# A selective-scan block on eight cores: TensorE makes the scan input of five states in the last steps

## The chip, the cores and the metric

The kernel runs on all eight cores of one Trainium2 chip; each core takes two of the sixteen images and the cores exchange nothing. Five engines with instruction streams of their own work on each core: TensorE (matrix products and transposes, into PSUM), VectorE, ScalarE (activation functions, each reading a table set), GpSimd and SyncE (which here only issues transfers). They meet at semaphores. The metric is the device time of the slowest core in microseconds (us). A change of some 0.3% is about what the runs can tell from none.

## The reference

Per image, 128 channels of 64x64 pixels (L = 4096 tokens):

```python
h = silu(depthwise_conv3x3(conv1x1(x, fc1)) + dw_b)        # 256 channels
xi, z = split(conv1x1(h, in_proj)); xi = silu(xi)
xs = stack([xi, reversed(xi)])                             # two directions k
dt, B, C = split(einsum('bkcl,kdc->bkdl', xs, x_proj_w), [16, 32])
dt = softplus(einsum(dt, dt_proj_w) + dt_proj_b); A = -exp(A_log)
# scan over the tokens, 16 states per channel:
hs = hs * exp(dt_t * A) + (dt_t * x_t) * B_t;  y_t = sum_n hs[n] * C_t[n]
y = ys[0] + reversed(ys[1]) + Ds * xs                      # per direction
y = layernorm(y) * silu(z); y = conv1x1(y, out_proj)
y = layernorm(y); out = conv1x1(y, fc2) + x
```

All data are 32-bit floats.

## The kernel before

**Steps.** A core walks 32 steps: 2 images x 2 directions x 8 windows of 512 tokens; direction 0 forward (steps 0 to 7 and 16 to 23), direction 1 reverse (8 to 15 and 24 to 31). A step takes the 16 states n in turn, each for both halves a of the 256 channels (128 partitions each). The text calls the 16 turns of each engine's loop its slots.

**One state.** VectorE multiplies dt*x (held in PSUM, `dtx_bank`) by the row B_n broadcast over the partitions (`bc_rows`) into `u_bank[a]`, one PSUM bank per half (`make_u`, L1276), then runs the scan instruction over 512 tokens (L1283), half 1 first. ScalarE has made decay = exp(dt*A_n) in SBUF (`decays`, L1003) two slots ahead. GpSimd multiplies the states by C_n (`hc`, L1395), TensorE adds hc over n by transposing it into `y_bank` (`add_y`, L578), three slots later. Rings of four buffers hold decay, h and hc, so VectorE can be at most four states ahead of GpSimd.

**Exchanged states.** For some states the two operands of the scan swap places: GpSimd makes u for both halves in SBUF, in the buffer of the decay (L1382), and ScalarE writes the decay into the u banks (`swapped_decays`, L1023), each half as soon as the scan before has left the bank. VectorE then has only the two scans. Pairs (state, slot) say which states and after which slot of GpSimd; a slot above the state means the step before:

```python
EXCHANGED_EARLY = ((2, 15), (8, 4), (11, 8))        # steps 1 to 6
EXCHANGED = ((4, 0), (6, 3), (8, 5), (11, 8))       # other forward steps
EXCHANGED_POST = ((4, 0), (6, 3), (8, 5), (10, 7))  # reverse steps
```

**Around the scan.** The convolution, in_proj and silus of half windows run ahead of the scan (`UNITS`: an early and a late one in steps 0 to 6, a late one in steps 7 to 20, none in steps 21 to 31) and go to DRAM. SyncE's queue, in the order of the step, loads the next window's xi and the direction's weights (`load_window`), z and x, and stores results. For the next step TensorE makes the low ranks (`low_ranks`, L612), ScalarE copies them (`copy_low`, L955) and stores B and C to DRAM, whence they return broadcast (`load_bc`), two states a load; then dt is projected (`dt_proj`, L622), softplus is made of it on ScalarE, and GpSimd adds and multiplies dt and dt*x (L1367, L1377). In reverse steps (and the first two of the second image) finished windows are gated, normalized (`moments_out`, `inverse_root`, `normalize`), projected (`out_proj`, `turn1`, `turn2`, `fc2`) and stored (`finish_out`, L1038). Every engine's order is written out by slot in its `step` function; `pre_bank` and `post_bank` are the PSUM banks that these stages share.

Of the kernel before, what the change touches and what calls it, by code (L numbers as in the profile page):

```python
# [22 lines left out]
ALU = mybir.AluOpType  # L23
# [8 lines left out]
P = 128  # L32
# [27 lines left out]
AHEAD = 4  # L60
# [34 lines left out]
EXCHANGED = ((4, 0), (6, 3), (8, 5), (11, 8))  # L95
EXCHANGED_POST = ((4, 0), (6, 3), (8, 5), (10, 7))

# [47 lines left out]

def is_direct(q):

    return q < 2 * DIRECT
# [79 lines left out]
def build(nc, d):  # L228

    ctx = ExitStack()  # L230
    with ctx:
# [19 lines left out]
        split_rows = sb("split_rows", [SPLIT_ROWS, 2 * INNER])  # L251
# [19 lines left out]
        eps = sb("eps", [P, 1])  # L271

# [71 lines left out]

        s_first = sem("first_constants_loaded")
# [43 lines left out]
        s_fill = sem("dtx_in_psum")  # L389

# [182 lines left out]
        def _(pe):  # L573
# [175 lines left out]

            def project(st, n):  # L750

                if st.last:
                    return
                s1, par = st.s + 1, 1 - st.parity
                if n == (3 if st.first else 1):

                    if st.finish is not None:
                        pe.wait_ge(s_xia, st.finish + 1)
                    low_ranks(s1, par)
                first_dt = 5 if st.first else 3  # L760
                if n in (first_dt, first_dt + 1):
                    dt_proj(s1, n - first_dt)
# [136 lines left out]
        def _(act):  # L899
# [73 lines left out]
            def fill_dtx(s1, a):  # L973
# [3 lines left out]
                nc.scalar.copy(dtx_bank[a][:, :], dtx[:, a, :]).then_inc(s_fill, 1)  # L977

# [115 lines left out]
            def step(st):  # L1094

                s, par, nxt = st.s, st.parity, 1 - st.parity
                for n in range(STATES):
# [14 lines left out]
                    if n == 0 and st.finish is not None:  # L1112
                        nc.scalar.preload_act_table_set(SILU_SET)
                        silu_xi_z(st.finish)
                        nc.scalar.preload_act_table_set(LN_EXP_SET)
                    if n == (6 if st.first else 1) and not st.last:
                        copy_low(s + 1, nxt)
                    if n in ((7, 8) if st.first else (3, 4)) and not st.last:
                        dt_linear(s + 1, n - (7 if st.first else 3))
                    if st.first:  # L1120
# [8 lines left out]
                        if n == 5:  # L1129
# [365 lines left out]
```

## Time and profile before

| | |
|---|---|
| median of 3 runs (range) | 1876.08 us (1873.23 to 1878.48) |
| the profiled execution: time, span of its slowest core | 1880.91 us, 1879.1 us |
| spans of the eight cores | 1864.1 to 1879.1 us |
| busy: VectorE (DVE), GpSimd (POOL) | 1732.5 us (92%), 1693.6 us (90%) |
| busy: TensorE (PE), ScalarE (ACT) | 1494.7 us (80%), 1297.0 us (69%) |
| mean granted TensorE clock, the profiled core | 0.780 of full |

The profile is of one execution, on the slowest core. Busy time is a sum over stages with different limits. The granted clock is the share of TensorE's full 2.4 GHz; it has two levels there, 0.5 (1.2 GHz) and 1.0, and a value between them is a mixture. The trace gives each instruction's start and duration, and in brackets the idle time before it with what ended it; "x2" means two in a row, merged.

### The profile page before, as it was taken

To read this page: it belongs to the slowest core of one execution; us is meant where nothing else is said; L and a number is where in the kernel's file an instruction comes from. 1 tells how busy PE (TensorE), PEld (TensorE's weight loads), DVE (VectorE), ACT (ScalarE), POOL (GpSimd) and SP (SyncE) were. 2 spreads that over 40 slices of the span, in tenths; PEclk is the share of its full clock that TensorE was granted. 3 is DMA by queue.
4 is the path that set the end of the run, shared out by engine and by line. 5 is a ranking of instruction groups with operands and counts; after the bars stand their busy time and mean duration, and the time that the engine had idled before them with its cause. 6 is when DMAs were issued, how large, how long until landed. Compare 5 with 4: busy or idle time off the path is not lost.

```text
span 1879.1 us, 22740 instructions; the slowest of 8 cores (1864.1 to 1879.1 us)
## 1 busy us (share of the span) xinstructions
PE 1494.7 (80%) x7012; PEld 1128.9 (60%) x7012; DVE 1732.5 (92%) x2088; ACT 1297.0 (69%) x2191; POOL 1693.6 (90%) x854
## 2 busy tenths in 40 slices
PE   5999998888888998898877887776665777776675
PEld 4777776666666766676655665554444555454553
DVE  1769999999989999999999999999999999999991
ACT  1777878777667787877787767665555676666653
POOL 0378889999989999999999999999999999999992
PEclk9788779987677777778989877865666577877776
DMA  3656554666555555556556555554545455545431
GB/s 79 189 164 178 168 172 165 211 190 198 186 185 182 176 200 174 188 176 201 187 191 207 192 182 186 193 193 159 169 174 182 170 177 173 188 174 182 171 135 33
DMA packets 111646, 328.90 MB, mean 175 GB/s; under 512 B 44982, under 2 KB 62608, under 8 KB 78756
## 3 DMA queue, kind: packets, MB, share of 16 engines
q10 hardware_dynamic: 38912, 270.55, 41.9%
q1 hardware_dynamic: 72612, 56.90, 10.8%
q8 instruction: 55, 0.90, 0.2%
q14 instruction: 67, 0.55, 0.1%
HBM read 304.35 MB, written 23.07 MB: 174 GB/s over the span
## 4 chain that ended last, share of the span: by engine, by line
POOL 31%; issue 18%; PE 4%; ACT 2%; DMA 0%; DVE 0%; POOLq 0%; SPq 0%; ACTq 0%; DVEq 0%
POOL hc L1395 19%; POOL decay L1382 7%; POOL dt L1367 2%; PE y_bank L578 2%; POOL dtx L1377 1%; POOL rstd L1349 1%; POOL gated L1360 1%; DMA dt_b<-in_dt_b 0%; PE pre_bank L588 0%; PE pre_bank L612 0%; ACT o L1071 0%; ACT yt L1071 0%; DVE h L1283 0%; ACT decay L1003 0%; PE u_bank L675 0%
## 5 line engine op out<-in xcount | busy, mean ns | idle before, releaser
L1395 POOL TENSOR_TENSOR hc<-h,bc_rows 128x1024 f32<-128x1024 f32 x512 | 1201.6, 2360 | 139.8 <-DVE h L1283 116.6
L578 PE MATMUL y_bank<-ident,hc 128*128 128x128 f32 x4096 | 685.2, 325 | 230.5 <-POOL hc L1395 209.7
L1283 DVE TENSOR_TENSOR_SCAN h<-decay,carry,u_bank 128x512 f32<-128x512 f32 x684 | 836.1, 1266 | 12.1 <-ACT carry L1017 12.1
L578 PEld LDWEIGHTS y_bank<-ident,hc 128*128 128x128 f32 x4096 | 580.6, 168 | 409.1 <-POOL hc L1395 306.7
L1003 ACT ACTIVATE decay<-dt,A 128x512 f32<-128x512 f32 x788 | 521.3, 713 | 76.8 <-DVE h L1283 55.5
L1276 DVE TENSOR_TENSOR u_bank<-dtx_bank,bc_rows 128x512 f32<-128x512 f32 x788 | 502.0, 684 | 7.8 <-ACT dtx_bank L977 7.8
L1382 POOL TENSOR_TENSOR decay<-dtx,bc_rows 128x1024 f32<-128x1024 f32 x118 | 278.9, 2363 | 5.5 <-DMA bc_rows<-bc_scratch 5.5
L1283 DVE TENSOR_TENSOR_SCAN h<-u_bank,carry,decay 128x512 f32<-128x512 f32 x212 | 258.7, 1263 | 16.8 <-issue 14.7
L1023 ACT ACTIVATE u_bank<-dt,A 128x512 f32<-128x512 f32 x236 | 161.4, 689 | 142.3 <-DVE h L1283 141.2
L588 PE MATMUL post_bank<-x_halo,conv_w 128*128 128x256 f32 x504 | 139.3, 429 | 12.8 <-ACT xi L917 10.2
L588 PE MATMUL pre_bank<-x_halo,conv_w 128*128 128x256 f32 x504 | 140.8, 427 | 0.0
L1283 DVE TENSOR_TENSOR_SCAN h<-decay,u_bank 128x512 f32<-128x512 f32 x104 | 120.7, 1202 | 6.6 <-ACT carry L1017 6.0
L588 PEld LDWEIGHTS post_bank<-x_halo,conv_w 128*128 128x128 f32 x504 | 104.8, 218 | 29.4 <-issue 14.4
L612 PE MATMUL pre_bank<-xi,low_w 128*48 128x512 f32 x128 | 90.5, 848 | 39.4 <-ACT xi_out L917 15.1
L588 PEld LDWEIGHTS pre_bank<-x_halo,conv_w 128*128 128x128 f32 x504 | 104.1, 218 | 14.8
L985 ACT ACTIVATE dt_exp<-pre_bank,dt_b 128x512 f32<-128x512 f32 x63 | 43.3, 687 | 73.9 <-PE pre_bank L622 73.6
L622 PE MATMUL pre_bank<-low_rows,dt_w 16*128 16x512 f32 x126 | 89.9, 800 | 1.7 <-ACT dt_lin L986 1.4
L1377 POOL TENSOR_TENSOR dtx<-dt,xi 128x512 f32<-128x512 f32 x62 | 79.3, 1278 | 0.0
L1367 POOL TENSOR_TENSOR dt<-dt_exp,dt_lin 128x512 f32<-128x512 f32 x62 | 79.2, 1277 | 0.0
L675 PE MATMUL post_bank<-out_w,gated 128*128 128x256 f32 x232 | 73.8, 453 | 2.8 <-ACT o L1049 2.8
L977 ACT COPY dtx_bank<-dtx 128x512 f32<-128x512 f32 x64 | 36.4, 588 | 47.2 <-DVE u_bank L1276 28.5
L612 PEld LDWEIGHTS pre_bank<-xi,low_w 128*48 128x48 f32 x128 | 17.4, 160 | 81.0 <-issue 45.6
(153 smaller groups left out, 1522.3 us busy)
## 6 DMA issues: line engine op xcount, KB each, us to landing
bc_rows<-bc_scratch ACTq DMA_DIRECT2D x256, 1024.0 KB, 5.3
xi<-xi_scratch SPq DMA_DIRECT2D x24, 512.0 KB, 6.1
z_in<-z_scratch SPq DMA_DIRECT2D x16, 512.0 KB, 6.8
z_scratch<-z_out SPq DMA_DIRECT2D x29, 256.0 KB, 4.9
xi_scratch<-xi SPq DMA_DIRECT2D x16, 256.0 KB, 4.0
xi_scratch<-xi_out SPq DMA_DIRECT2D x16, 256.0 KB, 5.8
x_in<-in_x SPq DMA_DIRECT2D x16, 256.0 KB, 7.1
out<-result SPq DMA_DIRECT2D x16, 256.0 KB, 2.2
```

Of the source, the lines that this page charges most:

```text
L578: return mm(out, in_, ident[:, :], is_transpose=True, start=start, stop=True, skip_group_check=True)
L588: last = mm(out, conv_w[:, tap, a * P:(a + 1) * P], x_halo[par][:, dy:dy + ROWS, dx:dx + W], start=(tap == 0), stop=False)
L612: last = mm(pre_bank[0:LOW, :], low_w[:, c, :], xi[par][:, c, :], start=(c == 0), stop=(c == HALVES - 1))
L622: mm(pre_bank[:, :], dt_w[:, a * P:(a + 1) * P], low_rows[0:RANK, :], start=True, stop=True).then_inc(s_dtp, 1)
L1003: last = run(decay[:, n % RING, a, :], dt[s % 2][:, a, :], ACT.Exp, scale=A[:, s // WINS % DIRS, a, n:n + 1])
L1023: run(u_bank[a][:, :], dt[s % 2][:, a, :], ACT.Exp, scale=A[:, s // WINS % DIRS, a, n:n + 1]).then_inc(s_sdecay, 1)
L1276: V.tensor_tensor(u_bank[a][:, :], dtx_bank[a][:, :], bc_rows[:, n % C_RING, 0, :], ALU.mult).then_inc(done, 1)
L1283: V.tensor_tensor_scan(h[:, n % RING, a, way], rows[0], rows[1], 0.0 if st.fresh else carry[:, n, a:a + 1], ALU.mult, ALU.add).then_inc(do ...
L1367: G.tensor_tensor(dt[par][:, a, :], dt_exp[:, a, :], dt_lin[:, a, :], ALU.add).then_inc(s_dt, 1)
L1377: G.tensor_tensor(dtx[:, a, :], dt[par][:, a, :], xi[par][:, a, :], ALU.mult).then_inc(s_dtx, 1)
L1382: G.tensor_tensor(decay[:, n % RING, :, :], dtx[:, :, :], bc_rows[:, n % C_RING, 0, :].rearrange("p (a n) -> p a n", a=1).broadcast_to((P, ...
L1395: G.tensor_tensor(hc[:, n % RING, :, :], h[:, n % RING, :, :], bc_rows[:, n % C_RING, 1, :].rearrange("p (a n) -> p a n", a=1).broadcast_t ...
```

## The change

In the steps without a convolution unit (21 to 31) one state, 3, is exchanged instead of four, and u of states 5, 7, 9, 11 and 13 is made by TensorE. For these, TensorE transposes the step's dt*x once (`turn_dtx`, slot 1), ScalarE copies it to SBUF (`copy_turned`); GpSimd multiplies the identity by the row B_n, giving four 128x128 diagonal blocks (`make_diagonal`, three slots ahead of the state, alternating in two buffers that the convolution units used); and TensorE multiplies the transposed blocks by them into `u_bank` (`diagonal_u`), each half when the scan before has left the bank. VectorE has only the scans there. In forward steps outside these, state 12 is exchanged instead of 11. The low ranks of the next step move from TensorE's slot 1 to 2 in the rebuilt steps. ScalarE's order changes in all steps: `finish_out` and `affine1` stand ahead of the other work of their slots, `moments_out` comes one slot earlier, `copy_low` goes from slot 1 to the end of slot 2, the silus of the unit before go to a later place in slot 0, the late unit's hidden silu from slot 13 to 14 in steps 1 to 6, and two groups of silus of step 0 come earlier.

```diff
-EXCHANGED = ((4, 0), (6, 3), (8, 5), (11, 8))
+EXCHANGED = ((4, 0), (6, 3), (8, 5), (12, 8))
+EXCHANGED_ALONE = ((3, 15),)
+EXCHANGED_POST_ALONE = ((3, 15),)
+DIAGONAL_ALONE = ((5, 2), (7, 4), (9, 6), (11, 8), (13, 10))
+DIAGONAL_POST_ALONE = ((5, 2), (7, 4), (9, 6), (11, 8), (13, 10))
...
+            def turn_dtx(s):
+                pe.wait_ge(s_dtx, HALVES * (s + 1))
+                wait(pe, s_g, HALVES * windows_gated_before(s))
+                wait(pe, s_res, windows_finished_before(s))
+                for a, bank in enumerate((pre_bank, post_bank)):
+                    for j in range(BLOCKS):
+                        last = turn(bank[:, j * P:(j + 1) * P], dtx[:, a, j * P:(j + 1) * P], start=True)
+                    last.then_inc(s_turn, 1)
...
+            def diagonal_u(s, n, a):
+                count = s * STATES + n
+                if a == 1:
+                    pe.wait_ge(s_turned, HALVES * turned_before(s + 1))
...
+                        pe.wait_ge(s_diag, diagonals_before(count) - scalar_diagonals_before(count) + 1)
+                pe.wait_ge((s_h, s_h1)[a], count)
+                for j in range(BLOCKS):
+                    last = mm(u_bank[a][:, j * P:(j + 1) * P], dtx_t[:, j, a * P:(a + 1) * P],
+                              diagonal_at(diagonals_before(count))[:, j, :], start=True, stop=True)
+                last.then_inc((s_pu0, s_pu1)[a], 1)
...
                 for n in range(STATES):
-                    after_sums = st.early is None and n in (3, 4)
+                    if is_diagonal(s, n):
+                        for a in (1, 0):
+                            diagonal_u(s, n, a)
+                    after_sums = st.early is None and n in (3, 4, 5)
...
+            def copy_turned(s):
+                for a, bank in enumerate((pre_bank, post_bank)):
+                    act.wait_ge(s_turn, HALVES * turned_before(s) + a + 1)
...
+                    nc.scalar.copy(dtx_t[:, :, a * P:(a + 1) * P],
+                                   bank[:, :].rearrange("p (j n) -> p j n", j=BLOCKS)).then_inc(s_turned, 1)
...
-                    if n == (6 if st.first else 1) and not st.last:
-                        copy_low(s + 1, nxt)
...
+                    if n == (6 if st.first else 2 if diagonals(s) else 2) and not st.last:
+                        copy_low(s + 1, nxt)
...
+                    if st.post2 and n == FINISH_SLOT:
+                        finish_out(st.p2)
+                    if st.post1 and n in (13, 14):
+                        affine1(st.p1, n - 13)
                     if n == 2 and st.keep_y0:
...
-                        if n == 8:
+                        if n == 7:
                             moments_out(1, st.p2)
...
-                        if n == 10:
+                        if n == 9:
                             moments_out(0, st.p1)
...
-                    if not is_swapped(s, n):
+                    if not is_swapped(s, n) and not is_diagonal(s, n):
                         wait(dve, s_h1, count)
                         make_u(n, 1, s_u1)
...
+                    elif is_diagonal(s, n):
+                        dve.wait_ge(s_pu1, diagonals_before(count + 1))
...
+            def make_diagonal(s, n):
+                pool.wait_ge(s_bc[n // 2 % C_PAIRS], 16 * (2 * s + n // C_RING + 1))
+                wait(pool, s_pu0, diagonals_before(count) - 1)
...
+                G.tensor_tensor(diagonal_at(diagonals_before(count)),
+                                bc_rows[:, n % C_RING, 0, :].rearrange("p (j n) -> p j n", j=BLOCKS),
+                                ident.rearrange("p (j n) -> p j n", j=1).broadcast_to((P, BLOCKS, P)),
+                                ALU.mult).then_inc(s_diag, 1)
...
+                    for s1, n1 in diagonal_after(st.s, n):
+                        make_diagonal(s1, n1)
                     for s1, n1 in made_after(st.s, n):
                         make_u(s1, n1)
```

Code for diagonals made by ScalarE (`keep_b`, `scalar_diagonal`) comes with the diff, but its lists of states are empty.

## Rows read from the trace of the kernel before

**Rows 1.** Stretches: steps 1 to 20, 21, 23, 24, 26, 30; length, busy by engine, TensorE clock.

```profile
130.93:1234.54 1103.61, 948.06 (x4601) 724.62 (x4599) 1070.53 (x1262) 837.43 (x1389) 1049.03 (x521) 0.82 0.57 186
...
core 4: us, PE busy (x) PEld busy (x) DVE busy (x) ACT busy (x) POOL busy (x), PEclk, DMA share, GB/s
...
1234.54:1287.20 52.66, 34.58 (x137) 24.96 (x138) 52.07 (x57) 32.62 (x58) 51.75 (x25) 0.60 0.54 185
...
1339.39:1391.47 52.08, 33.57 (x137) 24.29 (x136) 51.96 (x57) 28.31 (x44) 51.10 (x25) 0.57 0.53 174
1391.47:1443.93 52.46, 32.66 (x155) 22.73 (x153) 50.14 (x57) 30.09 (x52) 51.55 (x25) 0.70 0.51 185
...
1497.62:1553.36 55.74, 39.47 (x193) 28.81 (x192) 55.31 (x74) 37.77 (x71) 55.45 (x31) 0.78 0.54 182
...
1722.58:1778.96 56.38, 39.84 (x196) 29.15 (x195) 55.42 (x74) 38.55 (x72) 56.09 (x31) 0.77 0.47 169
```

**Rows 2.** VectorE in order of time, step 27: start, duration, line, operation.

```profile
1570.38 1.27 DVE L1276 TENSOR_TENSOR u_bank<-dtx_bank,bc_rows 128x512 f32<-128x512 f32 x2
1571.56 2.44 DVE L1283 TENSOR_TENSOR_SCAN h<-decay,carry,u_bank 128x512 f32<-128x512 f32 x2
1573.94 2.46 DVE L1283 TENSOR_TENSOR_SCAN h<-u_bank,carry,decay 128x512 f32<-128x512 f32 x2
```

**Rows 3.** GpSimd in order of time, step 27.

```profile
1580.73 4.67 POOL L1395 TENSOR_TENSOR hc<-h,bc_rows 128x1024 f32<-128x1024 f32 x2
1585.37 2.35 POOL L1382 TENSOR_TENSOR decay<-dtx,bc_rows 128x1024 f32<-128x1024 f32 x1
1587.69 1.01 POOL L1349 TENSOR_TENSOR rstd<-var_eps,minus_half 128x4 f32<-128x4 f32 x1
...
1588.99 4.67 POOL L1395 TENSOR_TENSOR hc<-h,bc_rows 128x1024 f32<-128x1024 f32 x2
1593.61 1.28 POOL L1367 TENSOR_TENSOR dt<-dt_exp,dt_lin 128x512 f32<-128x512 f32 x1
1594.85 2.37 POOL L1395 TENSOR_TENSOR hc<-h,bc_rows 128x1024 f32<-128x1024 f32 x1
```

**Rows 4.** TensorE in order of time, steps 19, 22 and 27.

```profile
1177.20 1.09 PE L578 MATMUL y_bank<-ident,hc 128*128 128x128 f32 x8 [1.76 <-POOL hc L1395]
1178.13 1.89 PE L601 MATMUL post_bank<-hidden,in_w 128*128 128x256 f32 x8
...
1316.64 1.97 PE L578 MATMUL y_bank<-ident,hc 128*128 128x128 f32 x8 [0.35 <-POOL hc L1395]
1318.95 1.71 PE L578 MATMUL y_bank<-ident,hc 128*128 128x128 f32 x8 [0.34 <-POOL hc L1395]
...
1585.45 1.58 PE L578 MATMUL y_bank<-ident,hc 128*128 128x128 f32 x8 [0.36 <-POOL hc L1395]
```

**Rows 5.** Stretches of 2 us in steps 19 and 22; columns as in Rows 1.

```profile
1160.20:1162.20 2.00, 2.00 (x13) 1.75 (x12) 2.00 (x3) 0.94 (x2) 2.00 (x2) 1.00 0.81 270
...
1297.20:1299.20 2.00, 2.00 (x9) 1.64 (x8) 2.00 (x4) 0.07 (x1) 1.96 (x1) 0.50 0.00 0
...
1319.20:1321.20 2.00, 1.47 (x8) 1.23 (x7) 2.00 (x3) 0.97 (x2) 2.00 (x2) 0.73 0.68 254
```

**Rows 6.** In order of time: ScalarE, TensorE, VectorE around steps 12, 13 and 17.

```profile
780.15 2.06 ACT L1071 ACTIVATE yt<-yt,shift,rstd 128x256 f32<-128x256 f32 x4
782.12 0.67 ACT L1038 ACTIVATE result<-post_bank,fc_b 128x512 f32<-128x512 f32 x1
...
795.85 3.62 PE L612 MATMUL pre_bank<-xi,low_w 128*48 128x512 f32 x4 [5.49 <-DMA dt_b<-in_dt_b]
...
809.15 2.46 DVE L1283 TENSOR_TENSOR_SCAN h<-u_bank,carry,decay 128x512 f32<-128x512 f32 x2 [3.06 <-issue]
...
1036.92 2.46 DVE L1283 TENSOR_TENSOR_SCAN h<-u_bank,carry,decay 128x512 f32<-128x512 f32 x2 [2.46 <-issue]
```

**Rows 7.** ScalarE and VectorE in order of time, step 2.

```profile
190.40 0.58 ACT L955 COPY low_rows<-pre_bank 48x512 f32<-48x512 f32 x1 [0.22 <-PE pre_bank L612]
...
193.96 2.46 DVE L1283 TENSOR_TENSOR_SCAN h<-u_bank,carry,decay 128x512 f32<-128x512 f32 x2 [0.65 <-issue]
```

More of the change, by code:

```diff
@@ L750, in project @@
             def project(st, n):
-                if st.last:
-                    return
                 s1, par = st.s + 1, 1 - st.parity
-                if n == (3 if st.first else 1):
+                turned = len(diagonals(st.s)) > 0
+                if n == 6 and not st.last and diagonals_by_scalar(s1):
+                    turn_b(s1)
+                if n == 1 and turned:
                     if st.finish is not None:
                         pe.wait_ge(s_xia, st.finish + 1)
-                    low_ranks(s1, par)
@@ L760, in project @@
-                first_dt = 5 if st.first else 3
-                if n in (first_dt, first_dt + 1):
-                    dt_proj(s1, n - first_dt)
+                        pe.wait_ge(s_za, st.finish + 1)
+                    turn_dtx(st.s)
+                if n == (3 if st.first else 2 if turned else 1):
+                    wait(pe, s_bturned, b_turned_before(st.s + 1))
+                    if turned:
+                        pe.wait_ge(s_turned, HALVES * turned_before(st.s + 1))
+                    if st.finish is not None:
+                        pe.wait_ge(s_xia, st.finish + 1)
+                    if not st.last:
+                        low_ranks(s1, par)
@@ L764, in step @@
+                dt_slots = (5, 6) if st.first else (3, 4) if not turned else (3, 5) if st.late is None else (3, 4)
+                if n in dt_slots and not st.last:
+                    dt_proj(s1, dt_slots.index(n))
             def step(st):
@@ L1111, in step @@
                             load_bc(s + 1, nxt, m - STATES // 2)
[L1112 to L1115, printed above, removed]
[L1116 to L1119 removed]
+                    if n in ((7, 8) if st.first else (4, 5) if diagonals(s) else (3, 4)) and not st.last:
+                        dt_linear(s + 1, n - (7 if st.first else 4 if diagonals(s) else 3))
                     if st.first:
@@ L1135, in step @@
                             nc.scalar.preload_act_table_set(LN_EXP_SET)
+                    if n == 6 + 1 and not st.last and diagonals_by_scalar(s + 1):
+                        keep_b(s + 1)
+                    for state, slot in diagonals_by_scalar(s):
+                        if n == slot:
+                            scalar_diagonal(s, state)
                     if made_ahead(s, n + 3):
@@ L1158, in step @@
                         total_y(s, st.p1)
-                    if n == (9 if st.first else 5) and not st.last:
+                    if n == (9 if st.first else 6 if diagonals(s) else 5) and not st.last:
                         dt_softplus(s + 1)
+                    if n == 0 and st.finish is not None:
+                        nc.scalar.preload_act_table_set(SILU_SET)
+                        silu_xi_z(st.finish)
+                        nc.scalar.preload_act_table_set(LN_EXP_SET)
                     if n == 15 and not st.last:
```

113 lines of the change are left out of this document (103 added, 10 removed).

## The prediction

> **What bounds the kernel now.** I read the span cut at the start of each step first. In the eleven steps that the change rebuilds, 21 to 31, two engines share the bound [rows 1]. Steps 21 to 23 (forward direction, no output work) take 52.1 to 52.7 us, with VectorE busy 52.0 and GpSimd 51.1 to 51.8: VectorE sets the pace, GpSimd is one us behind. Steps 26 to 30 (reverse direction, with the two norms, the gates and the projections) take 55.7 to 56.4 us, GpSimd busy 55.5 to 56.1, VectorE 55.3 to 55.4: GpSimd is the bound. ScalarE (28 to 39) and TensorE (33 to 40) have room, at a granted TensorE clock of 0.57 to 0.78.
>
> Then each engine in order of time, for pitches, start to start, since neighbouring instructions overlap a little. VectorE [rows 2]: a pair of u products 1.18 us, a pair of scans 2.38 (2.36 in most states). A plain state costs 3.54, an exchanged one 2.36. So a forward step with four exchanged states is 16 x 2.36 + 12 x 1.18 = 51.9, which is what rows 1 show. GpSimd [rows 3]: hc 2.32, a full u for an exchanged state 2.32, one dt or dtx product of 128x512 1.24, an inverse root with its shift 1.30. A forward step is 16 x 2.32 + 4 x 2.32 + 4 x 1.24 = 51.4; a reverse one adds two gates (128x512, 1.24 each) and two inverse roots: 56.4. That too is the measured step.
>
> **The change, VectorE.** One state is exchanged instead of four, five have u made by TensorE: six states without a u pair instead of four. Saved: 2 x 1.18 = 2.36 us per step. New floors: 49.5 forward, 53.0 reverse (55.4 less 2.36).
>
> **GpSimd.** It loses three full u products (6.96) and gains five diagonals. The trace has no such product; 128x512 by a broadcast operand. Nearest row: the 128x512 products at 1.24, and hc shows that a broadcast operand costs nothing visible beyond its size; upper bound 2.32, a 128x1024 product; below 1.24 nothing speaks for it. I take 1.24: 6.2. Net gain 0.76 per step: floors 50.6 forward, 55.6 reverse. So the change moves forward steps from a VectorE bound to a balance, and reverse steps stay on GpSimd, with 0.76 of the 2.36 showing.
>
> **TensorE.** Per diagonal state two groups of four f32 products of 128 columns, each after a scan frees its u bank. In the trace an f32 product appears as two records, so a group is eight records of 128 columns, as the eight transposes of one half-state's hc are: 1.09 us at full clock, 1.97 at half [rows 4]. Upper bound: eight records of 256 columns, 1.89 at full clock (1178.13); lower: half of the transposes, 0.55. I take 1.09 and 1.97. The group for half 1 runs while VectorE scans half 0 of the state before. Start to start, a scan lasts 1.18, and ends 0.09 later in its record; with 0.05 us from release to start at each end (the transposes at 1585.45 follow the hc that ends at 1585.40 as closely [rows 3, 4]), the next scan of half 1 can begin 1.27 + 0.1 + 1.09 = 2.46 after the last one began, against 2.36 without the dependence: a stall of 0.1 us per diagonal state at full clock. At half clock half 1 is 0.98 late (1.27 + 0.1 + 1.97), and half 0's group can only begin when half 1's is through, at 3.3, and takes some 1.7 queued: scan 0 begins at 5.1 instead of 3.54, 1.55 late per state.
>
> Which clock? In step 22 TensorE is at 0.50 around state 3, though busy throughout (1297.20); it rises only near 1320, after groups of transposes close together [rows 4, 5]. In the diagonal stretch (states 5 to 13) one pair of states, 5.9 us, holds two transposed states (2 x 1.97 at half clock) and two groups (2 x 1.97): 7.9 us of work in 5.9. TensorE then never pauses, and where step 19's conv fills it the clock is 1.00 [rows 5]; at that level the work is 4.4 of 5.9, and with pauses like the 1.76 ahead of 1177.20 the trace shows groups still at 1.09 [rows 4]. I take the first diagonal state at half clock, the other four at full: 1.55 + 0.4 = 1.95 per step. One page of the Trainium skill speaks against this: "TensorE: Matmul & The Clock Gate", Part 4, PE-mode transpose, says that transposes do not count as the engine's activity in the way matmuls do. This trace disagrees: the groups at 1316.64 and 1318.95, with nothing between them, are transposes, and the clock rose there. By that rule the stretch would hold only half the counted work and could stay slow, which is the first rival.
>
> The cover of the stalls: forward, VectorE's 49.5 + 1.95 = 51.45 passes GpSimd's 50.6 and sets the step; reverse, 53.0 + 1.95 = 55.0 stays under 55.6.
>
> Also on TensorE: eight transposes of dtx at slot 1 (two groups, 2 us at half clock) before low_ranks, which moves from slot 1 to 2. Behind them wait the y transposes of the step before; hc needs those only four states later, so they lie in TensorE's 12 to 18 idle us. **ScalarE** gains two copies of 128x512 out of PSUM (at most 0.67 each, as the result's copy [rows 6]); its exchanged decays become plain ones. It has 18 us a step to spare [rows 1]. If ScalarE were late here, dt_linear and with it the next decays would come late; dt is needed only at GpSimd's slot 9.
>
> **ScalarE's order, all steps.** Four things move. (1) finish_out goes ahead of normalize in slot 12. Step 12 makes its result at 782.12 behind 2.06 us of normalize; SyncE's queue (step's order: store_out, then load_window) stores it and only then loads the next xi and the direction's weights; in step 13 TensorE waits 5.49 us for the last of them, and VectorE 3.06 at state 4 [rows 6]. Step 17 loses 2.46 the same way. 2 us earlier returns about 2 us in each: 4.0. Elsewhere these loads land in time and it is worth nothing. (2) copy_low goes from slot 1 to the end of slot 2, so that the exchanged decays of state 2 no longer stand behind it: steps 1 to 6 lose 0.3 to 2.4 us there; in step 2 copy_low at 190.40 ends 0.7 before VectorE's gap [rows 7]. Later in the same step TensorE's conv is the pace of the first three, so I count 2.0 in all. TensorE's dt_proj waits for copy_low, but has conv or y work ahead of it. (3) The moments go a slot earlier, behind statistics that VectorE has made by then; (4) state 12 for 11 in forward steps, more slack for the same work. Both: 0. Step 0's silus: 0, within 2 either way, since TensorE is its pace.
>
> **The sum.** Steps 21 to 23: 3 x 52.3 to 3 x 51.45: -2.5. Step 24, 52.5 to GpSimd's 50.6 plus 0.3 of friction: -1.6. Step 25, bound by GpSimd as they are: -0.8. Steps 26 to 30: 5 x 0.76 = -3.8. Step 31, without the next step's dt, is VectorE's: -0.4 (2.36 less 1.95). Together -9.1. ScalarE's order -6.0. In all -15: the profiled execution, 1880.9 us around a span of 1879.1, goes to 1866; the median of the runs, 1876.1, is 4.8 below it and goes to **1861**.
>
> **Rivals.** *TensorE stays at half clock* and all five states stall. Forward 49.5 + 7.75 = 57.2, four steps, +4.8 each; reverse 53.0 + 6.2 (the statistics at state 7 cover one) = 59.2, seven steps, +3: +40, less 6: about 1910. It decides from about the second slow state a forward step on, and the fourth of a reverse one. For it: the 0.57 to 0.60 of steps 21 to 23. Against: the extra work itself. *The diagonal costs more than 1.39 on GpSimd* (6.96 / 5): no gain in reverse steps; at 2.32 each step gains 4.6 there, about 1910 again. Against: 128x512 products all cost 1.24. *The time is hidden or eaten*: two slow states a step forward, the reverse 0.76 lost to waits of a GpSimd that now needs TensorE's y transposes and products in one queue, late loads that come late anyway: -3 to 0, 1873 to 1876. For it: in states 3 to 7 of a reverse step TensorE's one queue also holds the output projection, y0 and skip. *The order is worth more*: VectorE's gaps in steps 1 to 20 add up to 33 us (1103.6 less 1070.5 [rows 1]); with a third of them or more instead of 6: 1845 to 1854.
>
> **Chances.** Forecast 0.50 (1854 to 1868), more 0.17, hidden 0.20, half clock 0.08, dear diagonal 0.05. A change of 0.3% (5.6 us) is about what can be told from none. Faster: 0.50 + 0.17 + 0.01 = 0.68; same: the hidden case, 0.20, and a little of the next two, 0.22; slower 0.10. Range, leaving 0.1 above and below: 1845 to 1877.
>
> **What would show it.** VectorE's u products fall by 11 x 2 x 2 = 44 and GpSimd's u from 118 to 85; diagonals near 1.25 us; steps 26 to 30 near 55.6; steps 21 to 23 near 51.5 with one stall at state 5; TensorE's clock in steps 21 to 25 at 0.75 or more. A clock still near 0.6, scans that wait 1 us for TensorE at every diagonal, or diagonals above 1.39 would make the prediction wrong; so would a new wait of ScalarE in the first 20 steps.

## The result and the profile after

The changed kernel is slower: median 1895.7 us (1881.7 to 1906.8, 17 runs) against 1876.5 (1870.7 to 1883.9, 17 runs) of the kernel before in the same session, ratio 1.0083, 95% interval 1.0060 to 1.0106. The prediction, 1861 us, had the sign wrong. The profiled execution of the changed kernel took 1899.5 us around a span of 1897.7 on core 4. The seven executions of the changed kernel in which every core's mean granted clock was 0.877 or more took 1881.7 to 1889.6 us (median 1882.8) and the other ten, of which one is left out of the ratio as slow, 1895.1 to 1906.8, so with no core's clock lowered the loss is about 6 us.

First the same stretches as in [rows 1], on core 4 (columns as there).

```profile
core 4: us, PE busy (x) PEld busy (x) DVE busy (x) ACT busy (x) POOL busy (x), PEclk, DMA share, GB/s
...
1231.06:1287.25 56.19, 41.29 (x239) 34.98 (x240) 50.31 (x53) 33.55 (x61) 52.21 (x28) 0.82 0.52 185
1343.47:1398.76 55.29, 36.05 (x220) 29.76 (x219) 50.12 (x53) 28.64 (x45) 50.21 (x27) 0.83 0.47 162
...
1509.18:1565.24 56.06, 45.96 (x286) 37.87 (x285) 53.33 (x69) 39.08 (x73) 55.77 (x33) 0.90 0.53 183
...
1739.79:1798.51 58.72, 48.14 (x289) 39.15 (x288) 53.33 (x69) 39.00 (x73) 56.53 (x33) 0.88 0.46 167
```

VectorE's work fell as planned: 50.3 busy in step 21 where it was 52.1, 53.3 in step 30 where it was 55.4 [rows 1]. But no engine fills the step now: step 21 takes 56.2 us with VectorE at 50.3 and GpSimd at 52.2. Before, the busiest engine was as long as the step. So this is waiting time, not work. Cut at the step starts, as medians over the eight cores: steps 0 to 20 went from 1163.4 to 1155.0 us, steps 21 to 30 from 543.8 to 565.4. (In the latter cores 0 to 5 took 555.1 to 567.5 at a granted clock of 0.86 to 0.87, cores 6 and 7 574 at 0.82 and 0.83.)

Who waits for whom stands in the page's groups (busy, mean ns, idle time just before, releaser):

```profile
L1478 DVE TENSOR_TENSOR_SCAN h<-decay,carry,u_bank 128x512 f32<-128x512 f32 x744 | 909.7, 1263 | 58.7 <-PE u_bank L893 41.2
...
L1471 DVE TENSOR_TENSOR u_bank<-dtx_bank,bc_rows 128x512 f32<-128x512 f32 x744 | 472.7, 681 | 2.5 <-ACT dtx_bank L1138 2.5
L1595 POOL TENSOR_TENSOR decay<-dtx,bc_rows 128x1024 f32<-128x1024 f32 x85 | 201.5, 2371 | 3.0 <-DMA bc_rows<-bc_scratch 3.0
```

The scans stand 41.2 us behind TensorE's new products (line 893). The u products fell to 744 (44 fewer) and GpSimd's full u to 85, both as predicted. The next fence takes TensorE alone, over steps 21 to 30, its transposes of hc:

```profile
L691 PE MATMUL y_bank<-ident,hc 128*128 128x128 f32 x1280 | 191.4, 303 | 84.1 <-POOL hc L1608 35.7 <-ACT y L1347 25.8 <-ACT yt L1219 22.6
```

So TensorE itself stands 48.4 us behind ScalarE's copy of the previous step's sums (y or yt: "the y copy" below). In the same stretch of the kernel before it stood 7.8 us there. One forward step, 22, starting at 1287.25, shows the whole chain: ScalarE, then TensorE, GpSimd's diagonal for state 5, VectorE.

```profile
1295.64 0.69 ACT L1211 ACTIVATE u_bank<-dt,A 128x512 f32<-128x512 f32 x1 [1.03 <-DVE h L1478]
1296.81 0.69 ACT L1211 ACTIVATE u_bank<-dt,A 128x512 f32<-128x512 f32 x1 [0.48 <-DVE h L1478]
1297.44 1.00 ACT L1347 COPY y<-y_bank 128x1024 f32<-128x1024 f32 x1
1298.34 0.57 ACT L1116 COPY low_rows<-pre_bank 48x512 f32<-48x512 f32 x1
...
1289.58 1.09 PE L691 MATMUL y_bank<-ident,hc 128*128 128x128 f32 x8
1298.59 1.94 PE L691 MATMUL y_bank<-ident,hc 128*128 128x128 f32 x8 [7.91 <-ACT y L1347]
1300.45 2.07 PE L735 MATMUL pre_bank<-low_rows,dt_w 16*128 16x512 f32 x2
1302.45 1.97 PE L691 MATMUL y_bank<-ident,hc 128*128 128x128 f32 x8
1304.22 3.62 PE L893 MATMUL u_bank<-z_out,dtx_t 128*128 128x128 f32 x16
...
1299.15 1.27 POOL L1586 TENSOR_TENSOR z_out<-bc_rows,ident 128x512 f32<-128x512 f32 x1
...
1306.17 1.28 DVE L1478 TENSOR_TENSOR_SCAN h<-decay,carry,u_bank 128x512 f32<-128x512 f32 x1 [3.51 <-PE u_bank L893]
1307.88 1.28 DVE L1478 TENSOR_TENSOR_SCAN h<-decay,carry,u_bank 128x512 f32<-128x512 f32 x1 [0.43 <-PE u_bank L893]
```

ScalarE's slot 2 holds the exchanged decays of state 3 ahead of the y copy, and these need state 2's scan: they end at 1297.5. The y copy's input was complete at 1290.7, where TensorE's last transposes end. It is read at 1297.44, 10.2 us into the step; in the kernel before it came 5.9 us into steps 21 to 24 and 6.9 into steps 26 to 30 (medians). TensorE meanwhile stands idle 7.91 us, and its granted clock falls in that pause (columns as above):

```profile
1292.00:1294.00 2.00, 0.00 (x0) 0.00 (x0) 2.00 (x4) 0.73 (x2) 1.89 (x2) 1.00 0.73 299
1296.00:1298.00 2.00, 0.00 (x0) 0.00 (x0) 2.00 (x3) 1.52 (x3) 1.15 (x1) 0.50 0.00 0
1300.00:1302.00 2.00, 2.00 (x5) 0.62 (x3) 2.00 (x3) 1.22 (x2) 2.00 (x2) 0.50 0.67 254
```

When it may go on, three groups stand in its queue ahead of the products of state 5, and all run at half clock (1.94 to 2.07 each, where 1289.58 still shows 1.09). The diagonal was ready at 1300.4; the products end at 1307.8.

The same queue at either clock, in reverse steps of the same execution: core 4, step 27, and core 3, step 28. In both the y copy is 10.18 us into the step.

```profile
1576.57 1.06 PE L691 MATMUL y_bank<-ident,hc 128*128 128x128 f32 x8 [3.18 <-ACT yt L1219]
1577.57 1.78 PE L735 MATMUL pre_bank<-low_rows,dt_w 16*128 16x512 f32 x2
1581.89 1.91 PE L788 MATMUL post_bank<-out_w,gated 128*128 128x256 f32 x4
1583.81 2.39 PE L893 MATMUL u_bank<-xi_out,dtx_t 128*128 128x128 f32 x16
```

```profile
1610.11 1.06 PE L691 MATMUL y_bank<-ident,hc 128*128 128x128 f32 x8 [1.69 <-ACT yt L1219]
1611.11 1.12 PE L735 MATMUL pre_bank<-low_rows,dt_w 16*128 16x512 f32 x2
1613.52 1.03 PE L788 MATMUL post_bank<-out_w,gated 128*128 128x256 f32 x4
1615.61 2.02 PE L893 MATMUL u_bank<-z_out,dtx_t 128*128 128x128 f32 x16 [0.95 <-POOL z_out L1586]
```

On core 4 the products come 7.2 us after the y copy lets TensorE go, and step 27 takes 58.4 us. On core 3 they come after 5.5, of which 0.95 is a wait for GpSimd's diagonal, and step 28 takes 55.3. Forward steps (21 to 23) take 54.6 to 56.5 us in the changed kernel, but for two of 24 at 51.2 and 51.5. Reverse ones (26 to 30) are spread from 55.3 to 58.7, with 60.7 to 61.5 on cores 6 and 7.

### The profile page after: what moved, and what is told of

Its sections match the earlier page's. It is cut to its first block, busy times and chain, and to the rows that moved or that the text cites. A ratio compares the mean times of both kernels' runs of the same rounds, so it can differ in the third digit from the quotient of the medians.

```text
span 1897.7 us, 24876 instructions; the slowest of 8 cores (1869.2 to 1897.7 us)
## 1 busy us (share of the span) xinstructions
PE 1512.3 (80%) x7980; PEld 1192.0 (63%) x7980; DVE 1710.2 (90%) x2044; ACT 1306.9 (69%) x2213; POOL 1686.5 (89%) x876
## 4 chain that ended last, share of the span: by engine, by line
POOL 15%; issue 13%; PE 10%; DVE 9%; ACT 2%; DMA 1%; DVEq 0%; ACTq 0%; POOLq 0%
POOL hc L1608 10%; DVE h L1478 6%; PE u_bank L893 4%; PE y_bank L691 3%; DVE u_bank L1471 2%; POOL decay L1595 2%; PE pre_bank L735 1%; POOL dtx L1578 1%; POOL dt L1567 1%; DMA bc_rows<-bc_scratch 1%; POOL rstd L1549 1%; POOL xi_out L1586 1%; PE post_bank L788 1%; POOL gated L1560 1%; ACT decay L1191 0%
## 5 line engine op out<-in xcount | busy, mean ns | idle before, releaser
L1478 DVE TENSOR_TENSOR_SCAN h<-decay,carry,u_bank 128x512 f32<-128x512 f32 x744 | 909.7, 1263 | 58.7 <-PE u_bank L893 41.2
L691 PE MATMUL y_bank<-ident,hc 128*128 128x128 f32 x4096 | 611.6, 302 | 190.5 <-POOL hc L1608 130.2
L691 PEld LDWEIGHTS y_bank<-ident,hc 128*128 128x128 f32 x4096 | 528.7, 156 | 326.4 <-POOL hc L1608 205.0
L1595 POOL TENSOR_TENSOR decay<-dtx,bc_rows 128x1024 f32<-128x1024 f32 x85 | 201.5, 2371 | 3.0 <-DMA bc_rows<-bc_scratch 3.0
L1211 ACT ACTIVATE u_bank<-dt,A 128x512 f32<-128x512 f32 x170 | 116.8, 690 | 115.5 <-DVE h L1478 115.2
L1478 DVE TENSOR_TENSOR_SCAN h<-u_bank,carry,decay 128x512 f32<-128x512 f32 x152 | 185.1, 1259 | 8.4 <-issue 6.4
L725 PE MATMUL pre_bank<-xi,low_w 128*48 128x512 f32 x128 | 73.7, 706 | 34.5 <-ACT xi_out L1077 28.3
L893 PE MATMUL u_bank<-xi_out,dtx_t 128*128 128x128 f32 x448 | 67.0, 307 | 28.2 <-DVE h L1478 28.2
L893 PE MATMUL u_bank<-z_out,dtx_t 128*128 128x128 f32 x432 | 67.4, 318 | 26.9 <-DVE h L1478 26.0
L893 PEld LDWEIGHTS u_bank<-xi_out,dtx_t 128*128 128x128 f32 x448 | 62.6, 218 | 35.4 <-issue 33.0
L893 PEld LDWEIGHTS u_bank<-z_out,dtx_t 128*128 128x128 f32 x432 | 63.0, 227 | 34.0 <-issue 32.4
```

The costliest lines, as they stand in the source:

```text
L691: return mm(out, in_, ident[:, :], is_transpose=True, start=start, stop=True, skip_group_check=True)
L725: last = mm(pre_bank[0:LOW, :], low_w[:, c, :], xi[par][:, c, :], start=(c == 0), stop=(c == HALVES - 1))
L893: last = mm(u_bank[a][:, j * P:(j + 1) * P], dtx_t[:, j, a * P:(a + 1) * P], diagonal_at(diagonals_before(count))[:, j, :], start=True, st ...
L1211: run(u_bank[a][:, :], dt[s % 2][:, a, :], ACT.Exp, scale=A[:, s // WINS % DIRS, a, n:n + 1]).then_inc(s_sdecay, 1)
L1478: V.tensor_tensor_scan(h[:, n % RING, a, way], rows[0], rows[1], 0.0 if st.fresh else carry[:, n, a:a + 1], ALU.mult, ALU.add).then_inc(do ...
L1595: G.tensor_tensor(decay[:, n % RING, :, :], dtx[:, :, :], bc_rows[:, n % C_RING, 0, :].rearrange("p (a n) -> p a n", a=1).broadcast_to((P, ...
```

## Experiments

**The order of ScalarE without the diagonals**, run twice:

```diff
-EXCHANGED_ALONE = ((3, 15),)
+EXCHANGED_ALONE = EXCHANGED
...
-DIAGONAL_ALONE = ((5, 2), (7, 4), (9, 6), (11, 8), (13, 10))
+DIAGONAL_ALONE = ()
```

(and the same for the reverse tables.) Expected:

> Edit: the rebuilt steps go back to four exchanged states (with 12 for 11 in forward ones) and no diagonals; ScalarE's new order stays in all steps. The trace has steps 0 to 20 about 10 us shorter in the changed kernel on the cores at the higher clock. If that is ScalarE's order and the rest of the loss is the rebuilt steps': steps 21 to 30 back at 543 to 545 us, the whole -8 to -10 us, -0.5%. If the gain of the first steps were chance, or if it is given back later: within 0.2% of the kernel before.

> The new order of ScalarE alone once more, beside the two: steps 21 to 30 at 543 to 544.5, ratio 0.993 to 0.997. If the diagonals at full clock are worth anything, the two above come out below this by 0.1 to 0.4 per cent; if not, this stays the fastest.

Measured: ratio 0.9948 (0.9926 to 0.9969), and 0.9914 (0.9897 to 0.9931) beside other runs of the kernel before, the second better than was expected. Steps 21 to 30 stay at 543.8 us; the gain is nearly all ahead of them: step 0 goes from 64.6 to 60.8, steps 1 to 6 from 324.5 to 320.0, steps 12 to 17 from 342.2 to 341.1 (medians). So the diagonals with one exchanged state cost 1.3 to 1.7% by themselves, and the order hides part of it. A third of the gain comes from a place that I had put at nothing: at the end of step 0 VectorE's wait for the filled dtx bank falls from between 5.7 and 6.6 us to 1.2 on every core. The change has four silus in slot 3 there that stood in slot 5, and the next step's dt work follows behind them; that this is the cause was not tried by itself.

**The y copy first.** In slot 2 of the rebuilt steps ScalarE takes the y copy ahead of everything else:

```diff
 for n in range(STATES):
+    if n == 2 and diagonals(s) and st.post1:
+        total_y(s, st.p1)
     if n + 2 < STATES:
...
-    if n == 2 and st.post1:
+    if n == 2 and not diagonals(s) and st.post1:
         total_y(s, st.p1)
```

(the forward steps' copy into y0 likewise.)

> Edit: in the eleven rebuilt steps ScalarE's copy of the y bank (y0 or total y, slot 2) stands ahead of the decays of states 4 and 5 and of the exchanged decays of state 3; all else as changed. Theory 1 (order): the changed kernel loses because TensorE's queue waits for this copy, 10.2 us into the step instead of 4.7, behind decays that wait for the scan of state 2; then two y additions and a dt projection stand ahead of the first diagonal state. Then the wait at state 5 (3.0 to 4.6 us in most steps) falls under 1.5, forward steps go from 55 to 56 to 52 to 53, reverse ones from 58.5 to about 56, and the whole goes from +0.8% to about -0.5% of the kernel before. Theory 2 (clock): TensorE is at half clock when the first diagonal state comes, whatever stands ahead; then state 5 still waits 1.5 to 3 us, steps stay at 54 or more, and the whole stays within +0.3 to +0.8%.

Measured: ratio 1.0019 (0.9997 to 1.0041). The copy comes at 4.5 us forward and 6.4 reverse; the wait at state 5 falls from 3.57 to 1.42 forward and from 2.96 to 0.34 reverse (medians; from here on "forward" takes in steps 21 to 24, those without output work though 24 is of the other direction, and "reverse" steps 26 to 30). Forward steps still take 54.5 and reverse ones 57.2 (56.9 on cores 4 to 7, whose clock was the higher here). In the reverse ones another wait took its place: in step 28 of core 6 (from 1594.52) the exchanged decays now stand behind the y copy and two states' plain decays. ScalarE, then VectorE:

```profile
1602.01 1.01 ACT L1219 COPY yt<-y_bank 128x1024 f32<-128x1024 f32 x1 [3.97 <-PE y_bank L691]
...
1602.91 2.56 ACT L1191 ACTIVATE decay<-dt,A 128x512 f32<-128x512 f32 x4
1605.38 1.29 ACT L1211 ACTIVATE u_bank<-dt,A 128x512 f32<-128x512 f32 x2
...
1606.15 2.46 DVE L1484 TENSOR_TENSOR_SCAN h<-u_bank,carry,decay 128x512 f32<-128x512 f32 x2 [2.10 <-issue]
```

**No exchanged state**, so that nothing on ScalarE stands ahead of the y copy for long:

```diff
-EXCHANGED_ALONE = ((3, 15),)
+EXCHANGED_ALONE = ()
```

> Edit: no state is exchanged in the rebuilt steps (state 3 is plain); five diagonals as before. Theory 1 (order): nothing on ScalarE waits for state 2's scans any more, the y copy comes some 5 us earlier in forward steps, and the wait at state 5 goes to under 1.5; VectorE pays 1.18 us for the u pair, GpSimd is relieved of 2.32: forward steps 51.5 to 52.5, reverse 55 to 56, the whole about -0.7%. Theory 2 (clock): the wait at state 5 stays at 1.5 to 3 us, steps of 54 forward, the whole at about +0.3%. Theory 3 (GpSimd's load is what counts): reverse steps fall by 2.3 us and forward ones do not fall.

Measured: ratio 1.0081 (1.0054 to 1.0107). The copy comes at 5.1 and 6.4 us and the wait at state 5 falls to 1.5 in both directions, the stall that I had predicted for half clock; its products take 3.75 us there. VectorE's idle time in steps 21 to 30 falls from 48.3 to 34.5 us, but the plain u pair of state 3 costs 1.18 a step, 11.8 in all, and the steps take 565.0, as long as the changed kernel's 565.4. So the early copy takes away the queue's part of the wait and leaves the half clock's, and the run gains nothing.

**The dt projections after the first diagonal state.** TensorE issues them at slots 5 and 6, ScalarE's use of them follows two slots later:

```diff
-dt_slots = (5, 6) if st.first else (3, 4) if not turned else (3, 5) if st.late is None else (3, 4)
+dt_slots = (5, 6) if st.first else (3, 4) if not turned else (5, 6) if st.late is None else (3, 4)
```

> Edit: in the rebuilt steps the two dt projections go from TensorE's slots 3 and 5 to 5 and 6, behind the first diagonal state, with ScalarE's parts of dt two slots later. Theory 1 (order): the copy of y is as late as before, but 1 to 2 us of queue (the first projection) are gone ahead of state 5: the wait there goes from 3.5 to about 1.5 to 2.5 in forward steps and from 3 to 1 to 2 in reverse ones, the whole to about +0.2%. Theory 2 (clock): with less work ahead of it TensorE is no warmer, the products of state 5 take 3.6 us as often as now, and the whole stays at +0.6 to +0.8%.

Measured: ratio 1.0083 (1.0056 to 1.0110; four runs). Forward steps fall to 52.9, wait at state 5 1.30. Reverse ones rise to 60.8, and the wait is at state 7 now, 4.91 us: there TensorE waits 2.19 us for ScalarE's dt_lin before the second projection, and the skip, y0 and state 7's products stand behind. The wait goes wherever TensorE's queue holds something late.

**Copy of the low ranks and y copy ahead of the exchanged decays, state 5's decays behind them:**

```diff
+if n == 2 and diagonals(s) and not st.last:
+    copy_low(s + 1, nxt)
+if n == 2 and diagonals(s) and st.post1:
+    total_y(s, st.p1)
-if made_ahead(s, n + 3):
+if not (n == 2 and diagonals(s)) and made_ahead(s, n + 3):
     decays(s, n + 3)
 if is_swapped(s, n + 1):
     swapped_decays(s, n + 1)
+if n == 2 and diagonals(s) and made_ahead(s, n + 3):
+    decays(s, n + 3)
```

(the forward steps' copy into y0 likewise; both copies are taken out of their later places.)

> Edit: in slot 2 of the rebuilt steps ScalarE takes the copy of the low ranks, then the y copy, then the exchanged decays of state 3, and the decays of state 5 last. Theory 1 (queue): the y copy comes at about 3.5 us forward and 7.5 reverse, the exchanged decays of state 3 are not delayed by it (they wait for the scan of state 2 until 8.4), the scan of state 3 no longer waits the 2.1 us seen with the y copy ahead of everything; the wait at state 5 falls to 1.0 to 1.5 (half clock) or 0.1 to 0.9 (full clock). Steps 52 to 53.5 forward, 55.4 to 56.5 reverse, steps 21 to 30 543 to 550, ratio 0.995 to 0.999. Theory 2 (what was left with the y copy first is the half clock and VectorE's and GpSimd's mutual waits, not the exchanged decays): reverse steps stay at 56 to 58.7, ratio 1.001 to 1.003.

Measured: ratio 0.9985 (0.9959 to 1.0011), steps 21 to 30 548.7, forward 52.8, reverse 56.2, no wait at state 3. Against the changed kernel that is 1% back, by order alone. The wait at state 5 is left at 1.34 and 0.73. Forward that is the half clock's part (products of 3.60 us). In reverse steps the products take 2.19, and ahead of them TensorE stands 2.3 us for GpSimd's diagonal in 38 of 40 steps: what is left there is another wait, for a diagonal whose turn on GpSimd comes behind a gate and hc.

**Four diagonals, state 5 plain**, alone and with the order just told:

```diff
-DIAGONAL_ALONE = ((5, 2), (7, 4), (9, 6), (11, 8), (13, 10))
+DIAGONAL_ALONE = ((7, 4), (9, 6), (11, 8), (13, 10))
```

> Edit: state 5 is plain again, four diagonal states are left (7, 9, 11, 13); ScalarE's order as in the changed kernel. VectorE's floors rise by 1.18 to 50.7 and 54.2, GpSimd's fall by 1.24 to 49.4 and 54.1. Theory 1 (the first diagonal state waits for the queue that is behind the y copy of the same step): state 7 is due 5.9 us later, when that queue is through, so no state waits more than 1.5 us: steps 51.5 to 52.5 forward, 55.2 to 56 reverse, steps 21 to 30 540 to 546, ratio 0.994 to 0.997. Theory 2 (the first diagonal state of a step is slow by itself, wherever it stands, because TensorE comes to it at half clock): the wait of 3 to 4 us moves to state 7; steps 54.5 to 55 and 57.5, ratio 1.003 to 1.005.

> Both edits: copy of the low ranks and y copy ahead of the exchanged decays in slot 2 of the rebuilt steps, and state 5 plain. If the waits have the queue behind the y copy as their cause, either edit takes them away and together they leave the floors: 50.7 plus 0.6 to 1.4 forward, 54.2 plus 1 reverse, steps 21 to 30 536 to 541, ratio 0.991 to 0.994, faster than the order alone (0.9948). If half clock at the products is the cause, 1.3 to 1.5 a step and more remain: 52 to 53 and 55.7 to 56.5, steps 21 to 30 543 to 548, ratio 0.995 to 0.998, no better than the order alone.

Measured: 0.9958 (0.9939 to 0.9978) with steps 21 to 30 at 548.5, and 0.9976 (0.9955 to 0.9997) with 551.2. State 7 waits 1.67 forward in the one, 1.49 in the other, and nothing in reverse steps: the wait of 3 to 3.6 us did not move with the first diagonal state, so it belonged to the queue. But both expected sums were too low. Together the edits do no better than either alone: there the products of state 7 take 3.75 us in forward steps, half clock, where with the late y copy they take 2.24 (medians). Once the queue is gone, the products at half clock are what is left, and an earlier y copy doesn't help there.

**Keeping TensorE busy while it waits.** ScalarE's order stays as in the changed kernel. TensorE repeats the low-rank product, the same values into the same bank, ahead of the transposes that wait for the y copy:

```diff
 if n == 0:
+    if turned_again(st):
+        low_again(st.s + 1, 1 - st.parity, 1 if st.k == 1 else 3)
     if left == 0:
         pe.wait_ge(s_y0, st.kept_before + 1)
```

(`turned_again` is true in the rebuilt steps but the last. ScalarE's copy of the low ranks now waits for the last pass.)

> Edit: in the rebuilt steps 21 to 30 TensorE repeats the low-rank product (the same values into the same bank, three more passes in forward steps, one more in reverse ones) just before the transposes that wait for ScalarE's y copy, so that it does not stand idle there; ScalarE's order stays as in the changed kernel, the y copy at 10.2 us. Theory 1 (the clock that TensorE falls to while it waits for the y copy makes the queue behind it too long): with the queue at full clock the products of state 5 begin at about 14.4 us forward and 16.8 reverse, the wait at state 5 falls from 3.5 to 0.1 and from 3.0 to 0.9; steps 51.5 to 52 forward, 55.5 to 56.3 reverse, steps 21 to 30 about 542 us instead of 567, ratio about 0.995. Theory 2 (the late y copy alone makes the wait, the clock is beside the point): no change, waits of 3 to 4 us, steps 55 to 56.5 and 57.5 to 58.7, ratio 1.008; if the extra passes delay the copy of the low ranks, up to 1.012.

Measured: ratio 0.9968 (0.9941 to 0.9996), steps 21 to 30 547.4: 18 us come back with the y copy still at 10.2. Forward steps take 53.6 where 51.5 to 52 was expected: in step 22 of core 0 states 4, 7 and 11 still wait 0.7 to 1.1 us each. The 0.84 left at state 5 of reverse steps is again the diagonal's, in 27 of 40. TensorE in step 22 (from 1264.07, three passes) and in step 24 (from 1370.05, one pass, as in the reverse steps), core 0:

```profile
1270.71 5.35 PE L737 MATMUL pre_bank<-xi,low_w 128*48 128x512 f32 x12 [1.89 <-POOL hc L1622]
1275.99 1.09 PE L691 MATMUL y_bank<-ident,hc 128*128 128x128 f32 x8
1277.01 1.12 PE L747 MATMUL pre_bank<-low_rows,dt_w 16*128 16x512 f32 x2
...
1279.29 2.24 PE L907 MATMUL u_bank<-z_out,dtx_t 128*128 128x128 f32 x16
...
1376.62 1.92 PE L737 MATMUL pre_bank<-xi,low_w 128*48 128x512 f32 x4 [1.89 <-POOL hc L1622]
1380.92 1.57 PE L691 MATMUL y_bank<-ident,hc 128*128 128x128 f32 x8 [2.39 <-ACT y L1361]
1382.42 2.07 PE L747 MATMUL pre_bank<-low_rows,dt_w 16*128 16x512 f32 x2
...
1387.04 2.51 PE L907 MATMUL u_bank<-z_out,dtx_t 128*128 128x128 f32 x16
```

Without the pause the queue runs at 1.09 and 1.12 a group, and state 5 waits 0.14 us; with a pause of 2.39 it falls to half clock on the way (1.57, 2.07), and state 5 waits 3.83. Same kernel, same execution: from the transposes to the products of state 5 it takes 3.30 us in step 22 and 6.12 in step 24. Of the 2.8 us between, 0.85 is the sum of y0, which step 24 has besides; the other 2.0 are the clock's. The Trainium skill, "TensorE: Matmul & The Clock Gate", "HAM oscillation — how this bites in real kernels", says that a long enough wait between bursts of matmuls drops the engine to its slow clock, so that the next burst starts slow. This trace agrees on the drop, with 2.07 against 1.12 us for the same two products, but the first group behind the pause was still partly fast (1.57).

**More of it**: three passes in steps 24 and 25 too, and one constant product at the ends of slots 8, 10 and 12 of steps 21 to 25; then the same with four diagonals; then the first of these with two passes instead of three.

```diff
-        low_again(st.s + 1, 1 - st.parity, 1 if st.k == 1 else 3)
+        low_again(st.s + 1, 1 - st.parity, 1 if st.post2 else 3)
...
+if n in (8, 10, 12) and turned_again(st) and not st.post2:
+    pe.wait_ge(s_lin, HALVES * (st.s + 2))
+    mm(pre_bank[:, :], ident[:, :], in_w[:, 0, :], start=True, stop=True)
```

> Edit: as keep_warm, with three extra low-rank passes instead of one in steps 24 and 25 as well (the steps of the reverse direction that have no output projection yet), and in steps 21 to 25 a product of the identity with a constant 128x512 tile into the idle bank of the dt projections at the ends of slots 8, 10 and 12, where TensorE waits 1.8 to 2.2 us for the scan ahead of the next diagonal state. Theory 1 (the products and the queue are slow because the clock falls whenever TensorE waits for another engine; full clock makes every diagonal state cost 0.1): the waits of about 1 us at one or two of the states 7 to 13 of a forward step go, so does the wait of 3.8 at state 5 of step 24; steps 21 to 23 51.2 to 51.7, step 24 about 51.5, step 25 about 53.8, reverse ones as with keep_warm (54.8 to 56.5); steps 21 to 30 about 538 us (keep_warm 545 to 548), ratio 0.992 to 0.994. Theory 2 (the rest is not the clock but the queue's length, which the extra products lengthen): steps 21 to 25 as with keep_warm or longer, ratio 0.997 or more.

> Both: keep_warm_more with state 5 plain. VectorE's floors 50.7 and 54.2, GpSimd's 49.4 and 54.1. Theory 1: nothing waits but 0.1 at each diagonal state and 0.8 at state 13 of reverse steps: 51.3 forward, 55.2 to 55.5 reverse, steps 21 to 30 535 to 539, ratio 0.991 to 0.993. Theory 2: as four_diagonals, 548, ratio 0.996, or longer by the extra products.

> Edit: as keep_warm_more, with two extra low-rank passes instead of three in steps 21 to 25, so that ScalarE's copy of the low ranks, and the carry of state 4 that is queued behind it on ScalarE, are not delayed (in keep_warm_more VectorE waits 1.78 us for that carry in step 22). Theory 1 (what keep_warm_more still lost forward is that wait alone): forward steps 50.8 to 51.2, at GpSimd's floor of 50.6, steps 24 and 25 51.5 and 53.5, reverse ones as before 54.7 to 56.8; steps 21 to 30 536 to 541 us, ratio 0.988 to 0.991 where the order alone on that chip gave 0.9914. Theory 2 (TensorE falls to half clock again in the pause that the missing pass leaves): the products of state 5 late again by 1 to 2 us, forward steps 52 to 53.5, ratio 0.993 to 0.995.

Measured: 0.9932 (0.9915 to 0.9950), 1.0000 (0.9980 to 1.0020) and 0.9908 (0.9879 to 0.9937), the last at a median of 1856.2 us. The order alone gave 0.9914 on the chip of the first two and stayed the fastest of the three there. With three passes the first diagonal state hardly waits (0.23 us forward), but steps 21 to 30 take 546.3 where 538 was expected, since a new wait has come: the copy of the low ranks is late by the third pass, and the carry of state 4 stands behind it on ScalarE. ScalarE, then VectorE, in step 22, core 0:

```profile
1277.06 0.58 ACT L1133 COPY low_rows<-pre_bank 48x512 f32<-48x512 f32 x1 [1.88 <-PE pre_bank L737]
...
1278.50 0.20 ACT L1222 COPY carry<-h 128x4 f32<-128x4 f32 x1 [0.87 <-ACT low_rows L1133]
...
1278.83 5.05 DVE L1495 TENSOR_TENSOR_SCAN h<-decay,carry,u_bank 128x512 f32<-128x512 f32 x4 [1.78 <-ACT carry L1222]
```

With four diagonals that wait stays, and state 7 waits 1.49 us, as products at half clock do: that expectation missed by 16 us (554.6 for steps 21 to 30). With two passes and five diagonals both are gone, as expected; steps 22, 24 and 28 of core 4:

```profile
1263.54:1314.40 50.86, 39.49 (x240) 28.89 (x239) 50.09 (x54) 29.77 (x52) 50.49 (x27) 0.94 0.51 178
...
1365.11:1415.55 50.44, 40.79 (x252) 30.72 (x251) 48.16 (x53) 30.96 (x54) 49.85 (x27) 0.94 0.55 186
...
1580.96:1635.75 54.79, 44.35 (x284) 34.66 (x283) 53.21 (x69) 38.90 (x73) 54.50 (x33) 0.97 0.53 185
```

GpSimd is as long as the step again. Steps 21 to 30 take 536.8 us, 28.6 less than in the changed kernel, with the same diagonals and the same order. Each extra product is work thrown away.

Medians over the eight cores of each profile; the last column stands beside 543.8 of the kernel before:

| kernel | ratio | y copy at, fwd / rev | wait at first diagonal state, fwd / rev | steps 21 to 30 |
|---|---|---|---|---|
| changed kernel | 1.0083 | 10.2 / 10.2 | 3.57 / 2.96 | 565.4 |
| y copy first | 1.0019 | 4.5 / 6.4 | 1.42 / 0.34 (state 3: 0.99) | 560.1 (557.4 on cores 4 to 7) |
| low ranks and y first | 0.9985 | 5.8 / 7.6 | 1.34 / 0.73 | 548.7 |
| four diagonals | 0.9958 | 10.2 / 10.2 | 1.67 / 0.00 | 548.5 |
| kept busy, one or three passes | 0.9968 | 10.2 / 10.2 | 0.35 / 0.84 | 547.4 |
| kept busy, two passes | 0.9908 | 10.2 / 10.2 | 0.14 / 0.92 | 536.8 |

## Why the prediction was wrong

**The step that failed** is the one that costs TensorE's queue and ScalarE's slot 2 at nothing. I looked at what is behind the added transposes of dtx ("they lie in TensorE's 12 to 18 idle us") and not at what is ahead of state 5's products: transposes of two states, a dt projection, in reverse steps y0 and the output projection too, the first of them waiting for the y copy. And I wrote that ScalarE's exchanged decays "become plain ones" and counted its 18 spare us, without placing the remaining exchanged state: state 3's decays wait for state 2's scan, and the y copy is written behind them. The idle share of an engine said nothing about when its queue could move. The price was 3.57 and 2.96 us at state 5 instead of 1.55. The waits at the five diagonal states add up to 5.1 us in steps 21 to 23 and 4.5 in steps 26 to 30 (means over the cores) where the sum has 1.95. With them VectorE's floors of 49.5 and 53.0 come to 54.6 and 57.5; the steps took 55.3 and 57.9. So the step on the cover of the stalls fell too: in reverse steps VectorE with its waits passed GpSimd's 55.6.

**The clock step was half right.** Group times at either level hold: the two groups of a state take 1.95 to 2.24 us at full clock, where twice 1.09 is 2.18, and 3.62 to 3.75 at half, where twice 1.97 is 3.94. (The eight transposes in 1.09 us are those of a whole state, not of half a one as the prediction has it; its sum per pair of states counts them rightly.) At full clock a diagonal state stalls 0.14 (0.10 predicted), at half clock and with nothing queued ahead 1.34 to 1.49 (1.55 predicted). "TensorE then never pauses" failed: it pauses 7.9 us at the y copy, and by up to 2.2 us ahead of later diagonal states, so some of these come at half clock as well (0.89 median at state 13 forward). The view that rows 5 are from had said so: in step 22 of the kernel before the clock did not only rise near 1320; it had been at 1.00 from 1291.20 to 1295.20, and after the rise it was back at 0.50 at 1325.20, behind a pause of 2.91 us:

```profile
1293.20:1295.20 2.00, 1.88 (x10) 1.15 (x10) 2.00 (x3) 1.42 (x3) 2.00 (x2) 1.00 0.98 352
...
1325.20:1327.20 2.00, 0.38 (x3) 0.08 (x2) 2.00 (x3) 0.40 (x2) 2.00 (x2) 0.50 0.94 389
```

The sign that I had named, a mean clock of 0.75 or more in steps 21 to 25, came out (0.81 to 0.84 on core 4) and told nothing: the mean hides the few microseconds ahead of state 5.

**Feedback that I missed.** The two causes multiply: the late copy makes the pause, the pause halves the clock, and the halved clock doubles the queue that the copy released late. Either one removed gives back most of 21.6 us: order 16.7, later first state 16.9, no pause 18.0. That is why a rival that I gave 0.08 for the clock alone, and one that I gave 0.20 for the queue alone at 0 to -3 us, did not add up to the case that came.

**Right:** the diagonal on GpSimd, 1.27 us, 1.23 from start to start (1.24 predicted); the counts; the floors. With most of the waits gone, in the kernel with two passes, steps 22 to 24 take 50.4 to 50.9 on core 4 (GpSimd's 50.6 predicted as the floor), step 21 52.2, and reverse ones 54.8 to 56.5 (55.6). Steps 21 to 30 then gain 7.0 us where I had 8.7.

**ScalarE's order** was worth more: -10.8 and -10.1 us in steps 0 to 20 in its two runs instead of -6.0, and by other terms. Steps 12 to 17 gave 1.1 for 4.0; steps 1 to 6 4.5 for 2.0; step 0, "TensorE is its pace", 3.9 for 0: its end waited for ScalarE's fill of dtx.

Whether the diagonals themselves are worth keeping is near the limit of the measurement: two passes gave 0.9908, the order alone 0.9914 and 0.9948, and they were not run side by side. This stays open.

## What to carry to other kernels

Before an operation is moved to an engine with idle time, write out that engine's queue in order from its last wait to the operation, and ask what each waited-for instruction itself stands behind on its own engine. Price that queue at the clock that TensorE has after the wait, not at the one it has when busy. If such a pause cannot be ordered away, throwaway products in it can pay, as long as nothing waits for their end: two passes gained where three brought a new wait.

## What the runs showed of the hardware

Work added to an engine off the critical path made the kernel faster: 28.6 us in ten steps, for 43.2 us of TensorE's time in throwaway products (27.8 of the low ranks, 15.4 of the constant one, on core 4). And the kernel's time now hangs on TensorE's clock: in the profile of the two-pass kernel, core 2 at a granted clock of 0.85 in steps 21 to 30 took 549.7 us for them and core 4 at 0.93 took 536.5. In the profile before, core 6 at 0.65 took 543.3 there and core 0 at 0.70 took 543.5.
